# Edge tables in units of 128 edges, and 32 blocks of x1 read one pass earlier, in a two-layer graph network

**Profiler page.** One profiled execution on the slowest core, in us unless ns is written; L12 is line 12 of the kernel. 1 busy time (PEld: TensorE's weight loads), 2 busy tenths in 40 slices (PEclk: granted clock), 3 DMA queues, 4 the chain that ended last, 5 costly groups with the idle time before them and its releaser, 6 DMA issues. The chain is left out here.

```text
span 3491.9 us, 60633 instructions
## 1 busy us (share of the span) xinstructions
PE 2875.4 (82%) x12528; PEld 1716.8 (49%) x12529; DVE 2341.1 (67%) x4152; ACT 1579.1 (45%) x5772; POOL 1868.2 (54%) x1929
## 2 busy tenths in 40 slices
PE   4887776677777776799998999999999999999860
PEld 2442222222222222588885666666666666666510
DVE  4653333333333333655556999999999999999976
ACT  2540000000000000222225999999999999999830
POOL 1017777777777774111114555555555555555476
PEclk9997777777777776899999999999999999999985
DMA  2447777777777775344447999999999999999648
GB/s 88 147 137 208 208 208 208 207 208 206 208 208 208 207 207 153 119 145 147 146 149 273 321 323 325 320 322 325 319 325 322 323 322 322 322 323 321 234 141 282
DMA packets 263475, 828.03 MB, mean 237 GB/s; under 512 B 35237, under 2 KB 35239, under 8 KB 263402
## 3 DMA queue, kind: packets, MB, share of 16 engines
q0 software_dynamic: 197504, 693.22, 60.9%
q1 hardware_dynamic: 58910, 121.60, 10.5%
q10 hardware_dynamic: 7020, 12.80, 1.0%
HBM read 750.45 MB, written 77.83 MB: 237 GB/s over the span
## 5 line engine op out<-in xcount | busy, mean ns | idle before, releaser
L1067 POOL DMA_INDIRECT kv<-kv_d,src_t x880 | 826.7, 939 | 623.2 <-PE psw L1200 455.8
L1086 ACT ACTIVATE kv<-kv 128x64 f32<-128x64 f32 x4400 | 1098.4, 334 | 14.3
L822 POOL DMA_INDIRECT rows<-y_d,src_t x880 | 844.0, 959 | 485.5 <-issue 248.6
L909 PE MATMUL pss<-rows,hot 128*128 128x512 f16 x1760 | 566.4, 454 | 266.6 <-DMA rows<-y_d,src_t 242.6
L1198 PE MATMUL psa<-kv,hot 128*128 128x256 f32 x1760 | 567.6, 404 | 57.2 <-DVE score L1127 26.7
L1111 DVE TENSOR_TENSOR kv<-kv,ps_q 128x1024 f32<-128x1024 f32 x440 | 535.0, 1216 | 18.5 <-issue 9.5
L1200 PE MATMUL psw<-kv,hot 128*128 128x264 f32 x1760 | 536.4, 387 | 0.0
L1121 DVE TENSOR_REDUCE score<-kv 128x16 f32<-128x1024 f32 x440 | 533.5, 1213 | 0.0
L1007 ACT ACTIVATE var<-var 128x512 f32<-128x512 f32 x2 | 1.3, 629 | 1136.4 <-DVE var L994 1136.4
L1182 PE MATMUL ps_q<-sums,hotT 128*128 x1760 | 454.3, 381 | 5.2 <-DVE kv L1111 5.2
L1198 PEld LDWEIGHTS psa<-kv,hot 128*128 128x128 f32 x1760 | 298.6, 189 | 276.3 <-issue 240.8
(11 more groups left out here) (184 smaller groups left out, 3255.8 us busy)
## 6 DMA issues: line engine op xcount, KB each, us to landing
kv_d<-o_sb SPq DMA_DIRECT2D x49, 512.0 KB, 2.8
rows<-y_d,src_t POOLq DMA_INDIRECT x880, 3.7
kv<-kv_d,src_t POOLq DMA_INDIRECT x880, 5.4
y_d<-y SPq DMA_DIRECT2D x49, 256.0 KB, 2.0
x_d<-x_sb SPq DMA_DIRECT2D x49, 256.0 KB, 3.3
h_d<-h SPq DMA_DIRECT2D x49, 256.0 KB, 3.4
h1b<-h_d SPq DMA_DIRECT2D x49, 256.0 KB, 3.0
x1b<-x_d SPq DMA_DIRECT2D x49, 256.0 KB, 4.5
```

Of the source, the lines that this page charges most:

```text
L822: pool.indirect_dma_start(rows[:, u, g, :], None, y_d[0:N, :], bass.IndirectOffsetOnAxis(src_t[:, m:m + 1], 0)).then_inc(rows_in[u], 16)
L909: nc.tensor.matmul(pss[:, ds(par, D)], hot[:, u, g, :], rows[:, u, g, part * D:(part + 1) * D], start=False, stop=(g == G - 1 and part == ...
L1067: pool.indirect_dma_start(kv[:, u, g, 0:2 * D], None, kv_d[0:N, :], bass.IndirectOffsetOnAxis(src_t[:, m:m + 1], 0)).then_inc(rows_in[u], 16)
L1086: last = nc.scalar.mul(v, v, kv[:, u, g, 2 * D + h:2 * D + h + 1])
```

**Timings so far.**

- time, median of 3 runs: 3496.01 us (3493.94 to 3497.24)
- profiled execution: 3494.88 us, span 3491.9 us
- busy PE, DVE, ACT, POOL: 82%, 67%, 45%, 54%
- layer 0's edge loop, 245 to 1310 us of the span: PE 72%, DVE 35%, POOL 76% busy, 207 GB/s, granted TensorE clock 0.75
- attention loop, 1850 to 3308 us: PE 95%, DVE 98%, ACT 90%, POOL 57% busy, 317 GB/s, clock 0.99
- `attended` and coefficients, 3308 to 3404 us: PE 65%, DVE 76%, POOL 67% busy, 144 GB/s
- end of the last pass, 3412 to 3492 us: DVE 69%, POOL 67% busy, 283 GB/s

**Reference program.**

```python
# layer 0: mean of the neighbours, two products, batch norm over nodes
h = relu(layernorm(x))
agg = segment_sum(h[src], dst, N)
mean_nb = agg / maximum(deg, 1)[:, None]
z = relu(mean_nb @ W_l.T + b_l + h @ W_r.T)
x = x + batchnorm(z) * gamma0 + beta0
# layer 1: edge attention with 8 heads of 64, batch norm over nodes
h = relu(layernorm(x))
Q, K, V = h @ Wq, h @ Wk, h @ Wv                  # each (N, 8, 64)
score = exp(clip((K[src] * Q[dst]).sum(-1) / 8, -5, 5))
att = segment_sum(V[src] * score, dst, N) / (segment_sum(score, dst, N) + 1e-6)
x = x + batchnorm(h + att) * gamma1 + beta1
```

**Patch.** The tables count items of 128 edges. Each step takes two consecutive items, which may belong to two windows; 782 blocks and 48 repeats make 830 items, and 416 steps. The fields of an item (new window, bank, column) stand beside each other in one table, and one read brings those of a step. TensorE and VectorE ask for a new window per item. The loop body of layer 0 has four steps, with four semaphores for the gathered rows. In `attend` a window is opened only after the clip of the following step. `prepare` handles tables of 832 and more entries (two PSUM banks a row) and gathers sources and destinations in one row of `ends`. `attended` also reads the first 32 blocks of x1 into SBUF, and `finish` uses them in place.

```diff
-    GE = G * P
-    GROUPS = -(-E // GE)
+    GROUPS = -(-E // P)
     U = 8
-    ITERS = -(-(GROUPS + WINDOWS - 1) // U)
+    HALF_U = U // 2
+    ITERS = -(-(GROUPS + WINDOWS - 1) // (U * G))
     STEPS = ITERS * U
+    NEW, PAR, COL, FIELDS = 0, 1, 2, 3
+    KEPT_FOURS = 8
+    KEPT = KEPT_FOURS * NB
...
 # aggregate, GpSimd
                             pool.wait_ge(ps_made, s + 1)
+                            if s >= HALF_U:
+                                pool.wait_ge(rows_in[s % HALF_U], 16 * G * (s // HALF_U))
...
 # aggregate, TensorE
-                        with pe.Fori(0, ITERS) as i:
-                            for u in range(U):
-                                s = i * U + u
-                                [par] = load_values(mybir.EngineType.PE, par_t, s, 1, D)
-                                [new] = load_values(mybir.EngineType.PE, new_t, s, 1, 1)
-                                with pe.If(new):
-                                    [at] = load_values(mybir.EngineType.PE, col_t, s, 1, (WINDOWS - 1) * WIDTH)
-                                    w = pe.value_load(win_t[0:1, ds(s, 1)], min_val=0, max_val=WINDOWS - 1)
-                                    open_window(w, at, par)
+                        with pe.Fori(0, 2 * ITERS) as i:
+                            hots, given = half(hot, i, G * P), half(rows, i, G * 2 * D)
+                            for u in range(HALF_U):
+                                s = i * HALF_U + u
+                                fields = load_fields(mybir.EngineType.PE, i, u, NEW, FIELDS * G, HALF_U)
                                 for g in range(G):
+                                    new, par, at = fields[g * FIELDS:(g + 1) * FIELDS]
+                                    with pe.If(new):
+                                        open_window(load_window(pe, i, u, g, HALF_U), at, par)
...
 # attend, VectorE: flush_ended
-                                [new] = load_values(mybir.EngineType.DVE, new_t, s, 1, 1)
-                                with dve.If(new):
-                                    [at] = load_values(mybir.EngineType.DVE, col_t, s - 1, 1, (WINDOWS - 1) * WIDTH)
-                                    [par] = load_values(mybir.EngineType.DVE, par_t, s - 1, 1, D)
-                                    dve.wait_ge(ps_made, s + U)
-                                    alone(dve)
-                                    flush(at, par)
+                                fields = load_fields(mybir.EngineType.DVE, *behind, PAR, FIELDS * G, U)
+                                for g in range(G):
+                                    par, at, new = fields[g * FIELDS:(g + 1) * FIELDS]
+                                    with dve.If(new):
+                                        dve.wait_ge(ps_made, s + U)
+                                        alone(dve)
+                                        flush(at, par)
...
 # attend, TensorE: expand
-                            [col] = load_values(mybir.EngineType.PE, col_t, s, 1, (WINDOWS - 1) * WIDTH)
+                            cols = load_fields(mybir.EngineType.PE, i, u, COL, FIELDS * (G - 1) + 1, U)
...
                             for g in range(G):
+                                q = slots[:, ds(cols[g * FIELDS] * 2, 2 * D)]
                                 for k in range(2):
                                     last = nc.tensor.matmul(ps_q[:, g * D:(g + 1) * D], hotT[:, u % 2, g * P:(g + 1) * P],
-                                                            slots[:, ds(col * 2 + k * D, D)], start=(k == 0), stop=(k == 1))
+                                                            q[:, k * D:(k + 1) * D], start=(k == 0), stop=(k == 1))
...
 # attend, TensorE: total
-                            [par] = load_values(mybir.EngineType.PE, par_t, s, 1, D)
-                            [new] = load_values(mybir.EngineType.PE, new_t, s, 1, 1)
-                            pe.wait_ge(clipped, s + 1)
-                            with pe.If(new):
-                                nc.tensor.matmul(ps_first[:, ds(par, HALF)], zero[0:1, 0:P], zero[0:1, 0:HALF],
-                                                 start=True, stop=False, skip_group_check=True)
-                                nc.tensor.matmul(ps_rest[:, ds(par, REST)], zero[0:1, 0:P], zero[0:1, 0:REST],
-                                                 start=True, stop=False, skip_group_check=True)
-                            pe.wait_ge(by_act, s + 1)
-                            pe.wait_ge(by_dve, s + 1)
+                            fields = load_fields(mybir.EngineType.PE, i, u, NEW, FIELDS * G, U)
+                            pars = fields[PAR::FIELDS]
+                            opened = fields[NEW] + fields[FIELDS + NEW]
+                            with pe.If(opened):
+                                pe.wait_ge(clipped, s + 2)
+                                open_banks(pars[1])
+                                with pe.If(opened - 1):
+                                    open_banks(pars[0])
                             for g in range(G):
+                                par = pars[g]
+                                if g == 0:
+                                    pe.wait_ge(by_act, s + 1)
+                                    pe.wait_ge(by_dve, s + 1)
...
 # attended, SyncE
+                        def fetch(w):
+                            sp.dma_start(x1_kept[:, ds(w * D, D)], x1_d[ds(w * P, P), :]).then_inc(x1_in, 16)
+
-                        with sp.Fori(0, FOURS) as i:
+                        with sp.Fori(0, KEPT_FOURS) as i:
+                            for b in range(NB):
+                                load(NB * i + b, b)
+                                fetch(NB * i + b)
+                        with sp.Fori(KEPT_FOURS, FOURS) as i:
                             for b in range(NB):
                                 load(NB * i + b, b)
...
 # finish, GpSimd
+                        def shift_kept(w):
+                            kept = x1_kept[:, ds(w * D, D)]
+                            nc.gpsimd.tensor_tensor(kept, kept, C_bc[:, :], ALU.add).then_inc(shifted, 1)
```

More of the change, by code:

```diff
@@ L53, in build @@
     FOURS = WINDOWS // NB
-    assert WINDOWS * WIDTH < 1 << 15 and N <= OUTSIDE and WINDOWS == 2 * PAIRS + 1 == NB * FOURS + 1 and TS <= 512 and GROUPS <= 512 and D == 512
-    src_pad = nc.dram_tensor("src_pad", (GROUPS + 1, GE), I32).ap()
-    dst_pad = nc.dram_tensor("dst_pad", (GROUPS + 1, GE), I32).ap()
+    KEPT_FOURS = 8
+    KEPT = KEPT_FOURS * NB
+    assert WINDOWS * WIDTH < 1 << 15 and N <= OUTSIDE and WINDOWS == 2 * PAIRS + 1 == NB * FOURS + 1 and D == BANK
+    assert BANK < TS <= 2 * BANK and BANK < GROUPS <= 2 * BANK and REST_E and GROUPS + WINDOWS - 2 <= G * (STEPS - 1)
+    ends = nc.dram_tensor("ends", (GROUPS + 1, 2 * P), I32).ap()
     y_d = nc.dram_tensor("y_d", (WINDOWS * P, 2 * D), F16).ap()
@@ L78, in build @@
         sums = sb(life, "sums", [P, WINDOWS * WIDTH])
[L79 to L83, removed]
+        src_t = sb(life, "src_t", [P, TS], I32)
+        rel_t = sb(life, "rel_t", [P, TS])
+        tab_t = sb(life, "tab_t", [1, TS * FIELDS], I16)
+        win_t = sb(life, "win_t", [1, TS], I16)
         zero = sb(life, "zero", [1, D], F32R)
@@ L116, in prepare @@
                 pos = sb(ctx, "pos", [P, 1])
-                step = sb(ctx, "step", [P, TS])
+                item = sb(ctx, "item", [P, TS])
                 passed = sb(ctx, "passed", [P, TS])
@@ L122, in prepare @@
                 win = sb(ctx, "win", [1, TS])
+                odd = sb(ctx, "odd", [1, TS], I16)
                 grp_col = sb(ctx, "grp_col", [P, TCH], I32)
                 win_col = sb(ctx, "win_col", [P, TCH])
[L125 to L131, removed]
+                eidx = sb(ctx, "eidx", [P, TCH, 2 * P], I32)
+                rel = sb(ctx, "rel", [P, TCH, P])
+                idf = sb(ctx, "idf", [P, TCH, P])
+                ps_f = pb(ctx, "ps_f", [P, 2 * BANK])
+                ps_b = pb(ctx, "ps_b", [P, 2 * BANK])
+                ps_c = pb(ctx, "ps_c", [P, BANK])
+                ps_t = [pb(ctx, f"ps_t{k}", [P, BANK]) for k in range(2)]
                 filled, padded, got_first = sem("filled"), sem("padded"), sem("got_first")
@@ L136, in prepare @@
                 summed_b, table_row, cols_ps, cols_sb = sem("summed_b"), sem("table_row"), sem("cols_ps"), sem("cols_sb")
-                rows_got, masked, turned, stored = sem("rows_got"), sem("masked"), sem("turned"), sem("stored")
+                rows_got, masked, turned, stored = sems("rows_got", TCH), sem("masked"), sem("turned"), sem("stored")
                 chain = sem("chain")
+                tab = tab_t[:, :].rearrange("p (m f) -> p m f", f=FIELDS)
+                PER = BANK // P
+                quarters = [(table, c, min(c + PER, TCH)) for c in range(0, TCH, PER) for table in range(2)]
                 @nc_block()
@@ L169, in _ @@
```

(78 more changed lines are left out.)

128 lines of the change are left out of this document (70 added, 58 removed).

**Predicted.** GpSimd was taken to pace layer 0's edge loop and VectorE attention; 61 + 75 + 18 - 25 - 8 - 3 = 118 us took 3496 to 3378 us. It predicted 3375 us, 3340 to 3420 in 8 of 10 cases.

**Effect.** New time over old: 1.281, so slower.

The changed kernel takes 4479.57 us (median of four runs, 4477.53 to 4481.41) against 3496.27 us before on the same chip: a ratio of 1.281, 95% interval [1.279, 1.284]. It is slower by 983 us, where 121 us less had been predicted.

| stretch (us) | before | after | difference | predicted |
|---|---|---|---|---|
| start to the first edge product of layer 0 | 254.9 | 261.3 | +6.4 | +3 |
| first to last edge product of layer 0 | 1108.8 | 1571.2 | +462.4 | -61 |
| dense work, start of attention | 505.6 | 504.3 | -1.3 | 0 |
| first to last multiply of attention | 1429.9 | 1968.4 | +538.5 | -75 + 25 |
| last multiply to the end | 192.7 | 174.4 | -18.3 | -18 + 8 |

The account below looks back on a forecast made before the run.

Parts of the forecast that it names:

- -61: Layer 0's edge loop: 24 fewer steps at GpSimd's 2.53 us a step save 61 us.
- -75 + 25: Attention loop: 24 fewer steps at 3.14 us save 75 us; later opening of 49 windows gives about 25 us back.
- One table read now brings all fields, so a step needs no more reads.: Attention loop: one table read brings every field, so reads per step do not increase; no cost was entered.
- where the prediction said none: Attention loop: TensorE's issue was said to have no slack.
- the branches "only" concern engines that follow the gathers: Layer 0's edge loop: the loop of four adds branches only on TensorE and VectorE, which follow the gathers; no cost entered.
- The rival that was named: Attention: branches and per-block addresses lengthen TensorE's issue 0.4 us in each of 416 steps, 166 us, ending at 3544; slower: 0.07.
- 18 us less from the resident blocks: Last pass: with 32 blocks of x1 resident, most of VectorE's 22.0 us wait before its additions goes, say 18 us.
- 8 us back for the doubled reads: Pass before the last: doubled reads were estimated to cost 8 us.
- The 8 and the 3 us: Estimated losses: 8 us for doubled reads in the pass before the last, 3 us for the larger tables.
- The later opening, priced at 25 us: Attention: an opened window waits for the next step's clip; the multiply starts about 0.5 us late, about 25 us over 49 windows.

**Why the prediction was wrong.**

**The main cause.** One table read that brings a step's six fields is not one read's price. TensorE's read of one value takes 0.29 us, of four 0.99 us, of five 1.23 us, of six 1.45 us, about 0.23 us for each further value ((1452 - 287) / 5 ns). These reads, the register arithmetic and the branches run in order in TensorE's instruction stream, and once the products ahead of them are used up, TensorE idles until they are through (1.91 us before the step at 788.26 us of the changed kernel). That stream now sets the length of a step in both edge loops: 2.53 to 3.74 us in layer 0 and 3.26 to 4.74 us in attention. With the three suspects alone put into the kernel before (wide reads, the loop of four with register addresses, a second branch), tables and 440 steps unchanged, the time was 4521.58 us beside 3493.50 us, a loss of 1028 us, as large as the change's own 983 us (in attention that kernel has the wide reads alone, at 4.27 us a step; in layer 0 all three). The wide reads are the largest part: the changed kernel with one-value reads took 3936.80 us instead of 4479.57, and the kernel before with wide reads alone 4091.75 us beside 3490.72.

**The step that failed first: "One table read now brings all fields, so a step needs no more reads."** It counted instructions and gave them one price. In attention the reads of a step rose from 0.86 us (three of one value) to 2.44 us (four values and six), and the step grew by 1.48 us. With wide reads alone in the kernel before, the reads rose by 1.64 us and the step by 1.02 us, so TensorE's issue had some 0.6 us of slack there, where the prediction said none; with the reads narrowed in the changed kernel, from 2.44 to 0.57 us, the step fell by 1.15 us, to 3.59. The 24 steps saved (416 in place of 440) are real, but they stand against 416 longer ones: 416 x 1.48 - 24 x 3.26 = 537 us, the 538.5 us by which attention grew.

**The second step that failed: in layer 0 the branches "only" concern engines that follow the gathers.** GpSimd set the pace there at 2.53 us, and an engine that follows was taken to be free. It is free only while its own stream is shorter than 2.53 us. Each part alone stayed near that floor: 2.56 us with the loop of four, 2.53 with the second branch, 2.84 with the wide reads. Together they made 3.81 us. The reason can be read from two steps. With wide reads alone the read for the next step starts 0.2 us after a step's first product, lasts 1.23 us, most of it under products already queued, and the next step comes 2.52 us after this one. With register addresses and a second branch as well, the same read starts 1.04 us after the first product, when little is queued to cover it, and the next step comes 3.52 us after this one. The other steps agree (medians over steps that open no window and begin after an idle time): the register addresses alone put the read off by 0.46 us, the second branch alone by 0.40 us, both together by 0.81 us, from 0.23 to 1.04 us; the step then lasts 3.49 us, where the wide reads alone give 2.56 us. So the changed kernel's GpSimd waits 582.5 us for TensorE where it waited 19.2 us before. The Trainium skill, page "Perfetto Trace Analysis", section "Sequencer Loop", states that a sequencer pushes engine instructions into a queue, but starts executing control instructions itself. The trace agrees: with the wide reads alone the read starts at 904.4 us, and products that stand ahead of it in the stream still start until 905.02 us.

**The rival that was named had the right place and a quarter of the size.** The strongest way to a slower kernel was put as TensorE's issue lengthened by 0.4 us a step by branches and per-block addresses, 3544 us. It was the issue, but by 1.48 us in attention and 1.21 us in layer 0, and it was priced for one loop only. The table reads were not in that sum at all.

**What the clock adds was not isolated.** From 400 to 1250 us, inside layer 0 (length, then busy us with counts of TensorE, its weight loads, VectorE, ScalarE and GpSimd, then TensorE's granted clock, DMA share, GB/s), the kernel before, after, and with the three parts together:

```profile
400.00:1250.00 850.00, 612.34 (x2537) 239.46 (x2535) 294.35 (x632) 0.00 (x0) 645.00 (x674) 0.75 0.73 208
```

```profile
400.00:1250.00 850.00, 509.76 (x1710) 198.61 (x1711) 200.42 (x430) 0.00 (x0) 432.67 (x450) 0.60 0.49 139
```

```profile
400.00:1250.00 850.00, 486.93 (x1658) 189.51 (x1656) 189.84 (x409) 0.00 (x0) 420.28 (x442) 0.60 0.49 136
```

TensorE runs a third fewer products in the same time (1710 against 2537), and its granted clock falls from 0.75 to 0.60. At the lower of its two levels (1.2 GHz) two row products last 1.03 us, at the upper (2.4 GHz) 0.60. The lower level alone is no reason for long steps: in the kernel before, steps that open no window and begin after an idle time follow each other after 2.51 us at the lower level (91 steps) and 2.52 us at the upper (102), and with the wide reads alone after 2.56 us at either. With the three parts together, and in the changed kernel, no such step ran wholly at the upper level, so what the clock adds there stays open.

**What was right.** The steps fell to 416, and the end of the run, from attention's last multiply on, gained 18.3 us net, where 18 us less from the resident blocks and 8 us back for the doubled reads were predicted: the wait of the additions fell from 22.0 to 6.0 us, and the doubled reads made VectorE wait 1.5 us. The start of the run, with the larger tables, took 6.4 us more instead of 3. The 8 and the 3 us had been put down without a row, and both were off by a factor of two or more; they are small beside the two loops.

**What stays open.** With narrow reads and the loop body of eight the changed kernel still took 3737.08 us, 246 us over the kernel before. Its per-block addresses, its second branch, the unpacking of codes and the later opening of windows were not separated; in attention they are 3.59 - 3.26 = 0.33 us a step. The later opening, priced at 25 us, was not changed by itself either. By the traces, the engine's idle time that the clip ended before the 49 openings was 5.4 us (5 times) in the changed kernel, where the long reads mostly outlast the clip, and 39.9 us (42 times) with one-value reads, so it weighs more once the reads are short. VectorE's reads were widened together with TensorE's and never alone. The traces speak against them as the cause: in layer 0 TensorE's idle time before a step's products was hardly for VectorE's matrices (at most 63 of 567 us in the changed kernel), and in attention, with the wide reads alone, nearly all of TensorE's idle time before the sums is its own issue (count, busy us, mean ns, idle before it and what ended it):

```profile
L1198 PE MATMUL psa<-kv,hot 128*128 128x256 f32 x1760 | 568.2, 404 | 454.2 <-issue 451.4 <-DVE score L1127 1.8 <-ACT kv L1086 1.0
```

**What to carry to other kernels.**

Price a table read by the values it brings, and pack what a step needs into one value where the registers can take it apart: this won back 543 us of the 983. Price the taking apart too, at about 0.1 us for each register instruction: in layer 0 it took back most of what the shorter reads had saved. Before making a loop's control richer, add up the reads, branches and address arithmetic of each engine's instruction stream and compare the sum with the pace of the loop, for engines off the critical path as well. Parts that each disappear under that pace alone still add up in the stream, so add them there, or try them together.

**What the runs showed of the hardware.**

- The time of a table read into registers grows by about 0.23 us with each value: on TensorE 287, 993, 1226 and 1452 ns (medians) for one, four, five and six values; on VectorE 286 ns for one value, 948 for four and 1389 for six.
- A register instruction is recorded with 32 to 79 ns, but the next instruction of the stream starts 93 to 137 ns after its start; after a branch of 207 ns it starts 58 ns after the end (medians, TensorE in layer 0).
- Where the read stands in the stream decides what it costs: 1227 ns begun 0.2 us after a step's first product left steps 2.52 us apart, begun 1.04 us after it 3.52 us apart.
- Costs of issue add up in the stream but not in the time: the three parts alone lengthened layer 0's mean step by 0.31, 0.03 and 0.00 us, the three together by 1.28 us, since each is first hidden under GpSimd's pace of 2.53 us. The start of the read moved by 0.46 and 0.40 us with two of the parts alone and by 0.81 us with all three.
- TensorE's granted clock went down as its work thinned out: 0.75 to 0.60 in layer 0, while its products there fell from 2537 to 1710 in 850 us.
